# A graph layer in fp32r pairs on one core: another timetable for the products, the ReLU, the moves, and a new order of the last weights product

## The chip, the cores and the metric

The kernel runs on one core of one Trainium2 chip. The metric is device time in microseconds, the median of several runs. Engines are named as in the profile: PE is TensorE's matmuls (PEld its weight loads), DVE is VectorE, ACT is ScalarE, POOL is GpSimd, SP is SyncE, which here only issues DMAs.

## What is computed

The reference, cut to what matters, with x of 4096 x 256 and adj of 4096 x 4096, all float32:

```
h = maximum(layernorm(x), 0)
deg = sum(adj, axis=1) + 1e-05
h_neigh = (adj / deg) @ h
out = h_neigh @ W_neigh.T + b_neigh + h @ W_self.T + b_self
x = x + relu(out)
```

## The kernel before

The 4096 rows of the output are cut into 8 blocks of 512 rows (Q = 8; a block is q in the code). For each block the 4096 columns of adj are cut into 16 units of 256 columns (U = 16), so there are 128 units in all (S = 128), numbered by s in the order in which they are worked on. The first two blocks are interleaved, so that units 0 to 31 belong to blocks 0 and 1 in turns; from unit 32 on, block 2 has units 32 to 47, block 3 has 48 to 63, and so on. The text calls the second block the one with q = 1, whose products come at units 56 to 61 of the timetable.

Every matmul works on numbers split in two: adj_hi is adj rounded to fp32r, adj_lo is what is left, and likewise h_hi and h_lo, w_hi and w_lo, p_hi and p_lo. For a unit, SP loads 512 KB of adj into one of six buffers (adj_raw), ACT writes adj_hi (L315) and DVE writes adj_lo (L442) into a ring of four, and PE does twelve matmuls of 512 columns in three stages of four: h_hi with adj_hi, h_lo with adj_hi, h_hi with adj_lo (L652; L668 to L670 in the unit that closes a block). Both splits of unit s wait until PE has done unit s - 4, so neither engine can be more than four units ahead. DVE also adds adj into a running sum for the degrees (L458), unless GpSimd's DMAs do that (L244 to L256).

Once per block there is other work, and a timetable in units says where it stands in each engine's program. The numbers are lists, one entry for each block:

- square_at: DVE transposes the block's h_hi and, a unit later, h_lo in squares of 32 (turn_squares, L513). From two units after square_at on, ACT moves the squares to their places, 16 moves a block, moves[q] of them per unit (move_squares, L349). The moves of block q wait until the own product of block q - 1 has been done.
- own_at: behind this unit PE multiplies the block's own h by W_self (own_product, 24 matmuls, L702). ACT copies the result out three units later (take_own, L357 and L358); that waits for GpSimd's last addition of the block before, since both use the tile own. GpSimd adds the bias (L271).
- product_at: the finished sum over 16 units is split into p_hi (ACT, L369) and p_lo (DVE, L519).
- weigh_at: PE multiplies it by W_neigh (weigh, 24 matmuls, L724); one unit later PE sums the degrees (L714).
- Four and five units after weigh_at, DVE computes the reciprocal degrees and joins the rows (join_rows, four L540, into own). Then ACT does the ReLU (L373), GpSimd adds x (add_x, L277) and SP stores the block.
- fold_at, halves_at, flip_at, runs_at: the degree sums on DVE (L467, L477, L488, L494).

The last block has no units behind it. Its sum is closed in two halves (close_last, L684 to L686), with the degree matmul between them; then weigh_last (L737) does the weights product into four banks, DVE joins them one by one (L613), and the rows are stored in four parts.

What each engine does within one unit is in a fixed order: the split first, then what the timetable adds, with the lower block first. All engines run their own programs and wait on semaphores.

Of the kernel before, what the change touches and what calls it, by code (L numbers as in the profile page):

```python
# [22 lines left out]
def gnn_layer(nc, x, adj, wn, ws, bn, bs, out):  # L23
# [26 lines left out]

    own_at = [40, 56, 68, 79, 89, 98, 108, 123]
    weigh_at = [44, 60, 72, 83, 93, 102, 114, 130]


    square_at = [30, 48] + [o - 10 for o in own_at[2:]]
    moves = [2, 3] + [2] * (Q - 2)
    degrees_at = [w + 1 for w in weigh_at[:-1]]

    product_at = [31, 46, 62, 74, 85] + [last_unit[q] + 3 for q in range(5, Q)]


    fold_at = [30, 33] + [last_unit[q] + 1 for q in range(2, Q - 1)]
    halves_at = [(32, 35), (47, 48)]
    flip_at = [37, 51, 55, 66] + [last_unit[q] + 2 for q in range(4, Q - 1)]
    runs_at = [38, 52, 65, 77, 88] + [last_unit[q] + 4 for q in range(5, Q - 1)]

# [5 lines left out]
    with ExitStack() as ctx:  # L72
# [105 lines left out]
        def _(sp):  # L178
# [22 lines left out]
            for s in range(S):  # L201
                load_unit(s)
                if s in (2, 3, 4):
                    load_x(s)
                if s >= 7 and s % 2 == 1 and (s + 3) // 2 < PAIRS:
                    load_x((s + 3) // 2)
                if s == 9:
                    sp.dma_start(w_raw[:, :, 0, :], wn).then_inc(s_w, 16)
                if s == 11:
                    sp.dma_start(w_raw[:, :, 1, :], ws).then_inc(s_w, 16)  # L210
                if s == 13:
                    sp.dma_start(b_raw[:, 0, :], bn.broadcast_to([P, F])).then_inc(s_b, 16)
                    sp.dma_start(b_raw[:, 1, :], bs.broadcast_to([P, F])).then_inc(s_b, 16)
                for q in range(Q - 1):
                    if s == weigh_at[q] + 12:
                        store_rows(q)
# [7 lines left out]
        def _(pool):  # L224
# [58 lines left out]
            for n, cols in enumerate((slice(0, 1), slice(1, 2), slice(2, 4))):  # L283
                pool.wait_ge(s_var, n + 1)
                nc.gpsimd.tensor_tensor(rstd[:, cols], rstd[:, cols], consts[:, 1, 0:cols.stop - cols.start], ALU.pow) \
                  .then_inc(s_rstd, 1)
                if n == 0:
                    make_fold(1)
            for s in range(S):
# [9 lines left out]
                for q in range(Q):  # L299
                    if s == own_at[q] + 5 and q < Q - 1:  # L300
                        add_bias(q)
                    if s == weigh_at[q] + 7 and q < Q - 1:
                        add_x(q)
# [6 lines left out]
        def _(act):  # L310
# [69 lines left out]
            for s in range(1, S):  # L380
# [9 lines left out]
                for q in range(Q):  # L390
                    for n in range(16):
                        if s == square_at[q] + 2 + n // moves[q]:
                            move_squares(q, n)
                    if s == min(own_at[q] + 3, S - 1):
                        take_own(q)
                    if s == product_at[q]:
                        product_high(q)
                    if s == weigh_at[q] + 6:
                        relu(q)
# [8 lines left out]
        def _(dve):  # L408
# [158 lines left out]
            for s in range(3, S):  # L567
# [14 lines left out]
                for q in range(Q):  # L582
                    if s == square_at[q]:
                        turn_squares(q, 0)
                    if s == square_at[q] + 1:
                        turn_squares(q, 1)
# [35 lines left out]
        def _(pe):  # L622
# [106 lines left out]
            def weigh_last():  # L729

                pe.wait_ge(s_owned, Q)
                for k in range(KC):
                    pe.wait_ge(s_plo, 2 * (Q - 1) + k + 1)
                    for t in range(UI):
                        cols = slice(t * P, (t + 1) * P)
                        for n, (m, w) in enumerate(((p_hi, w_hi), (p_hi, w_lo), (p_lo, w_hi))):
                            last = nc.tensor.matmul(banks[:, TAIL[t], 0:F], m[:, k, cols], w[:, k, 0, :],  # L737
                                                    start=(k == 0 and n == 0), stop=(k == KC - 1 and n == 2))
                        if k == KC - 1:
                            last.then_inc(s_weighed, 1)  # L740
# [54 lines left out]
```

## Time and profile before

| what | value |
|---|---|
| median of 3 runs | 418.06 us (417.65 to 418.41) |
| the profiled execution's own time | 418.01 us |
| its span in the profile | 416.2 us |
| granted TensorE clock, mean | 1.00 |
| busy: PE, DVE, ACT, POOL | 406.3, 368.2, 263.9, 119.2 us |
| DMA | 92.38 MB, mean 222 GB/s |

The span is counted from the first instruction to the last; the execution's own time is 1.8 us more. Times in rows are microseconds from the span's start. A row of a timeline has the start, the time to the end of its last instruction, the engine, line and operation, and in brackets how long the engine was idle before it and who released it. Successive instructions of an engine overlap a little, so a row's busy time is somewhat more than the distance to the next start.

### The profile page before, as it was taken

The numbers are of one execution on the slowest core, as the hardware profiler recorded it, in microseconds if no ns is written. First come the engines' busy times: TensorE is split into PE (matmuls) and PEld (weight loads), VectorE is DVE, ScalarE is ACT, GpSimd is POOL, SyncE is SP. The second block draws the span as 40 slices with busy tenths as digits, with TensorE's granted clock in tenths as the row PEclk, the third lists the DMA queues.
The fourth block names the chain that finished last, engine by engine and source line by source line (L and its number), as shares of the span: only waits on it lengthen the run. The fifth ranks groups of instructions, "written<-read, shape, count | busy, mean of one in ns | idle before, by whom it ended". The sixth has DMA issues, their size and how long they took to land.

```text
span 416.2 us, 5653 instructions
## 1 busy us (share of the span) xinstructions
PE 406.3 (98%) x1941; PEld 337.4 (81%) x1941; DVE 368.2 (88%) x462; ACT 263.9 (63%) x345; POOL 119.2 (29%) x120
## 2 busy tenths in 40 slices
PE   8999999999999979999999989999999999999995
PEld 4788888887888867888888878888788888888885
DVE  5899989999999789999799886898997995998964
ACT  5687577639932449539846856765966973498411
POOL 4567677410103031030203041103304129103020
PEclk9999999999999999999999999999999999999999
DMA  8988999898999437877777686567775674965101
GB/s 296 405 289 326 326 285 316 251 254 244 274 270 265 142 104 256 233 191 217 241 251 201 194 228 193 197 204 199 207 251 203 185 231 131 322 198 196 52 0 50
DMA packets 27644, 92.38 MB, mean 222 GB/s; under 512 B 3040, under 2 KB 4576, under 8 KB 27616
## 3 DMA queue, kind: packets, MB, share of 16 engines
q1 hardware_dynamic: 22864, 75.77, 50.8%
q0 software_dynamic: 4320, 15.73, 19.7%
q10 hardware_dynamic: 432, 0.52, 0.4%
q8 instruction: 15, 0.25, 0.2%
q14 instruction: 13, 0.11, 0.1%
HBM read 87.82 MB, written 4.19 MB: 221 GB/s over the span
## 4 chain that ended last, share of the span: by engine, by line
PE 77%; DVE 12%; issue 5%; ACT 3%; DMA 3%; DVEq 0%; ACTq 0%
PE banks L652 61%; PE banks L702 6%; PE banks L724 5%; DVE total L458 4%; DVE adj_lo L442 3%; DMA x_sb<-x_in 3%; ACT adj_hi L315 2%; DVE shared L513 1%; PE banks L629 1%; PE banks L668 1%; PE banks L669 1%; PE banks L670 1%; DVE shared L540 1%; DVE stats L411 1%; ACT ht L349 0%
## 5 line engine op out<-in xcount | busy, mean ns | idle before, releaser
L442 DVE TENSOR_TENSOR adj_lo<-adj_raw,adj_hi 128x1024 fp32r<-128x1024 f32 x127 | 166.5, 1313 | 29.6 <-ACT adj_hi L315 28.7
L315 ACT ACTIVATE adj_hi<-adj_raw 128x1024 fp32r<-128x1024 f32 x127 | 133.1, 1058 | 25.5 <-PE banks L652 23.9
L652 PE MATMUL banks<-adj_hi,h_hi 128*128 128x512 f32 x472 | 128.7, 395 | 2.3 <-ACT adj_hi L315 1.7
L652 PE MATMUL banks<-adj_lo,h_hi 128*128 128x512 f32 x472 | 126.6, 390 | 0.7 <-DVE adj_lo L442 0.7
L652 PE MATMUL banks<-adj_hi,h_lo 128*128 128x512 f32 x472 | 126.5, 390 | 0.0
L458 DVE TENSOR_TENSOR total<-total,adj_raw 128x1024 f32<-128x1024 f32 x90 | 116.6, 1296 | 0.0
L652 PEld LDWEIGHTS banks<-adj_hi,h_hi 128*128 128x128 f32 x472 | 86.6, 188 | 22.6 <-ACT adj_hi L315 5.0
L652 PEld LDWEIGHTS banks<-adj_lo,h_hi 128*128 128x128 f32 x472 | 88.4, 188 | 19.9 <-DVE adj_lo L442 1.7
L652 PEld LDWEIGHTS banks<-adj_hi,h_lo 128*128 128x128 f32 x472 | 88.6, 188 | 19.0 <-DVE h_lo L434 0.2
L349 ACT ACTIVATE ht<-shared 32x512 fp32r<-32x512 f32 x128 | 80.7, 630 | 30.6 <-PE banks L702 14.5
L277 POOL TENSOR_TENSOR x_sb<-x_sb,shared 128x1024 f32<-128x1024 f32 x7 | 28.3, 4048 | 67.3 <-ACT shared L373 67.3
L256 POOL DMA_DIRECT2D total<-adj_in x12 | 10.3, 857 | 83.8 <-PE banks L652 83.6
L271 POOL TENSOR_TENSOR shared<-shared,b_sum 128x1024 f32<-128x1024 f32 x8 | 20.8, 2601 | 29.5 <-ACT shared L358 29.5
L318 ACT ACTIVATE shared<-x_sb,shift,rstd 128x256 f32<-128x256 f32 x32 | 17.5, 592 | 16.1 <-POOL shift L235 13.1
L369 ACT ACTIVATE p_hi<-banks 128x512 fp32r<-128x512 f32 x16 | 9.0, 595 | 26.1 <-PE banks L724 12.7
L244 POOL DMA_DIRECT2D shared<-adj_in x12 | 10.4, 896 | 51.6 <-DMA shared<-adj_in 42.7
L702 PE MATMUL banks<-w_hi,ht 128*128 128x256 f32 x128 | 24.3, 283 | 0.0
L373 ACT ACTIVATE shared<-shared 128x1024 f32<-128x1024 f32 x7 | 7.4, 1062 | 22.7 <-DVE shared L540 22.7
L702 PEld LDWEIGHTS banks<-w_hi,ht 128*128 128x128 f32 x128 | 20.5, 192 | 0.3
L357 ACT ACTIVATE shared<-banks 128x512 f32<-128x512 f32 x8 | 4.7, 592 | 23.1 <-PE banks L702 17.5
L702 PE MATMUL banks<-w_lo,ht 128*128 128x256 f32 x64 | 18.1, 283 | 0.0
L231 POOL TENSOR_TENSOR rstd<-rstd,consts 128x2 f32<-128x2 f32 x14 | 15.8, 1125 | 1.1
(76 smaller groups left out, 345.9 us busy)
## 6 DMA issues: line engine op xcount, KB each, us to landing
adj_raw<-adj_in SPq DMA_DIRECT2D x128, 512.0 KB, 4.6
total<-adj_in POOLq DMA_DIRECT2D x16, 512.0 KB, 5.5
shared<-adj_in POOLq DMA_DIRECT2D x14, 512.0 KB, 7.8
x_sb<-x_in SPq DMA_DIRECT2D x14, 256.0 KB, 7.0
rows_out<-x_sb SPq DMA_DIRECT2D x7, 512.0 KB, 3.1
rows_out<-x_sb SPq DMA_DIRECT2D x3, 128.0 KB, 1.9
x_sb<-x_in ACTq DMA_DIRECT2D x1, 256.0 KB, 5.8
shared<-w_neigh SPq DMA_DIRECT2D x1, 256.0 KB, 5.3
```

What stands on the lines that cost most here:

```text
L231: nc.gpsimd.tensor_tensor(rstd[:, cols], rstd[:, cols], consts[:, 1, :], ALU.pow).then_inc(s_rstd, 1)
L244: pool.dma_start(total_dma[:, q, :, :], adj[q, u, :, :, :], accum_op=ALU.add).then_inc(s_dadd[q], 16)
L271: nc.gpsimd.tensor_tensor(own[:, :, :], own[:, :, :], b_sum[:, :, :].broadcast_to([P, UI, F]), ALU.add) \
L277: nc.gpsimd.tensor_tensor(x_sb[:, rows, :], x_sb[:, rows, :], own[:, :, :], ALU.add).then_inc(s_final, 1)
L315: nc.scalar.activation(adj_hi[:, s % RING, :, :], adj_raw[:, s % RAW, :, :], ACT.Copy).then_inc(s_hi, 1)
L318: return nc.scalar.activation(slot, x_sb[:, t, :], ACT.Relu, bias=shift[:, t:t + 1], scale=rstd[:, t:t + 1])
L349: nc.scalar.activation(ht[feats, :, :, :, rows].rearrange("p l t k r -> p l (t k) r"), shared[rows, 0:low + 1:low, :].rearrange("p l (n f) ...
L442: nc.vector.tensor_tensor(adj_lo[:, r, :, :], adj_raw[:, s % RAW, :, :], adj_hi[:, r, :, :].bitcast(F32), ALU.subtract).then_inc(s_lo, 1)
L458: nc.vector.tensor_tensor(total[:, q % 2, :, :], total[:, q % 2, :, :], adj_raw[:, s % RAW, :, :], ALU.add).then_inc(s_add, 1)
L652: done = nc.tensor.matmul(banks[:, MAIN[q % 2][k], :], m[:, j, k * P:(k + 1) * P], part[:, r, a, :], start=(j == 0 and stage == 0), stop=F ...
L702: last = nc.tensor.matmul(banks[:, SMALL[t // 2], (t % 2) * F:(t % 2 + 1) * F], ht[:, part, t, k, :], w[:, k, 1, :], start=(k == 0 and n = ...
L724: last = nc.tensor.matmul(banks[:, SMALL[t // 2], (t % 2) * F:(t % 2 + 1) * F], m[:, k, cols], w[:, k, 0, :], start=(k == 0 and n == 0), s ...
```

## The change

Other units in the timetable: the own products of blocks 1 to 7 now stand 11 apart, but the last, 10, (58, 69, 80, 91, 102, 113, 123 in place of 56, 68, 79, 89, 98, 108, 123), the weights products four units behind them. The transposes, moves, p_hi and p_lo, folds and flips follow with them or have entries of their own. The moves of the second block are two per unit for eight units, where they were three per unit for six; its first transposes stand at unit 45 instead of 48, its second still at 49. The ReLU stands eight units behind the weights product instead of six, GpSimd's addition nine instead of seven, and the store 13 instead of 12. At the start GpSimd raises the second tile's variance to its power ahead of three fills of a constant (make_fold) instead of behind them. In the last weights product the p_hi matmuls of a half now come first for all four row tiles, and the p_lo matmuls behind them.

```diff
-    own_at = [40, 56, 68, 79, 89, 98, 108, 123]
-    weigh_at = [44, 60, 72, 83, 93, 102, 114, 130]
+    own_at = [40, 58, 69, 80, 91, 102, 113, 123]
+    weigh_at = [44, 62, 73, 84, 95, 106, 117, 130]
-    square_at = [30, 48] + [o - 10 for o in own_at[2:]]
-    moves = [2, 3] + [2] * (Q - 2)
+    square_at = [(30, 31), (45, 49)] + [(o - 10, o - 9) for o in own_at[2:]]
+    move_at = [32, 50] + [o - 8 for o in own_at[2:]]
-    product_at = [31, 46, 62, 74, 85] + [last_unit[q] + 3 for q in range(5, Q)]
+    product_at = [31, 46, 63, 75, 86] + [last_unit[q] + 3 for q in range(5, Q)]
-    fold_at = [30, 33] + [last_unit[q] + 1 for q in range(2, Q - 1)]
+    fold_at = [30, 33, 50] + [last_unit[q] + 1 for q in range(3, Q - 1)]
-    flip_at = [37, 51, 55, 66] + [last_unit[q] + 2 for q in range(4, Q - 1)]
-    runs_at = [38, 52, 65, 77, 88] + [last_unit[q] + 4 for q in range(5, Q - 1)]
+    flip_at = [37, 51, 55, 68, 82, 98, 114]
+    runs_at = [38, 52, 67, 78, 89, 100, 115]
...
-                    if s == weigh_at[q] + 12:
+                    if s == min(weigh_at[q] + 13, S - 1):
                         store_rows(q)
...
-                if n == 0:
+                if n == 1:
                     make_fold(1)
...
-                    if s == weigh_at[q] + 7 and q < Q - 1:
+                    if s == weigh_at[q] + 9 and q < Q - 1:
                         add_x(q)
...
-                        if s == square_at[q] + 2 + n // moves[q]:
+                        if s == move_at[q] + n // 2:
                             move_squares(q, n)
...
-                    if s == weigh_at[q] + 6:
+                    if s == weigh_at[q] + 8:
                         relu(q)
...
             def weigh_last():
                 pe.wait_ge(s_owned, Q)
+                pe.wait_ge(s_plo, 2 * (Q - 1) + 1)
                 for k in range(KC):
-                    pe.wait_ge(s_plo, 2 * (Q - 1) + k + 1)
+                    if k == KC - 1:
+                        pe.wait_ge(s_phi, 2 * Q)
                     for t in range(UI):
-                        cols = slice(t * P, (t + 1) * P)
-                        for n, (m, w) in enumerate(((p_hi, w_hi), (p_hi, w_lo), (p_lo, w_hi))):
-                            last = nc.tensor.matmul(banks[:, TAIL[t], 0:F], m[:, k, cols], w[:, k, 0, :],
-                                                    start=(k == 0 and n == 0), stop=(k == KC - 1 and n == 2))
+                        for n, w in enumerate((w_hi, w_lo)):
+                            nc.tensor.matmul(banks[:, TAIL[t], 0:F], p_hi[:, k, t * P:(t + 1) * P], w[:, k, 0, :],
+                                             start=(k == 0 and n == 0), stop=False)
+                    if k == KC - 1:
+                        pe.wait_ge(s_plo, 2 * Q)
+                    for t in range(UI):
+                        last = nc.tensor.matmul(banks[:, TAIL[t], 0:F], p_lo[:, k, t * P:(t + 1) * P], w_hi[:, k, 0, :],
+                                                start=False, stop=(k == KC - 1))
                         if k == KC - 1:
                             last.then_inc(s_weighed, 1)
```

ScalarE around unit 50. Before, from the p_hi copies of unit 46 on (adj_hi is the split of a unit, ht the moves, L373 the ReLU):

```order
L369 ACTIVATE p_hi<-banks 128x512 x2
L315 ACTIVATE adj_hi<-adj_raw 128x1024 x4
L373 ACTIVATE shared<-shared 128x1024
L349 ACTIVATE ht<-shared 32x16x32 x3
L315 ACTIVATE adj_hi<-adj_raw 128x1024
L349 ACTIVATE ht<-shared 32x16x32 x3
```

And in the changed kernel, from the same copies on:

```order
L369 ACTIVATE p_hi<-banks 128x512 x2
L315 ACTIVATE adj_hi<-adj_raw 128x1024 x4
L349 ACTIVATE ht<-shared 32x16x32 x2
L315 ACTIVATE adj_hi<-adj_raw 128x1024
L349 ACTIVATE ht<-shared 32x16x32 x2
L315 ACTIVATE adj_hi<-adj_raw 128x1024
L373 ACTIVATE shared<-shared 128x1024
L349 ACTIVATE ht<-shared 32x16x32 x2
```

The ReLU of block 0 has moved behind the splits of units 51 and 52, and two moves stand in each unit.

VectorE from the running sum of unit 48 (here a copy, L455) to the split of unit 51. Before (L513 the transposes, L477 and L467 the degree sums, L526 to L533 the degrees, L540 the joined rows):

```order
L455 COPY total<-adj_raw 128x1024
L513 STREAM_TRANSPOSE shared<-h_hi 128x512 x2
L477 TENSOR_TENSOR sums<-sums,shared 128x512
L467 TENSOR_TENSOR sums<-total 128x512
L526 TENSOR_TENSOR picked<-banks,in_quarter 128x16
...
L442 TENSOR_TENSOR adj_lo<-adj_raw,adj_hi 128x1024
L458 TENSOR_TENSOR total<-total,adj_raw 128x1024
L513 STREAM_TRANSPOSE shared<-h_lo 128x512 x2
L540 SCALAR_TENSOR_TENSOR shared<-banks,deg,shared 128x256 x4
L442 TENSOR_TENSOR adj_lo<-adj_raw,adj_hi 128x1024
```

The changed kernel there, one unit further:

```order
L455 COPY total<-adj_raw 128x1024
L477 TENSOR_TENSOR sums<-sums,shared 128x512
L526 TENSOR_TENSOR picked<-banks,in_quarter 128x16
...
L442 TENSOR_TENSOR adj_lo<-adj_raw,adj_hi 128x1024
L458 TENSOR_TENSOR total<-total,adj_raw 128x1024
L513 STREAM_TRANSPOSE shared<-h_lo 128x512 x2
L540 SCALAR_TENSOR_TENSOR shared<-banks,deg,shared 128x256 x4
L442 TENSOR_TENSOR adj_lo<-adj_raw,adj_hi 128x1024
L458 TENSOR_TENSOR total<-total,adj_raw 128x1024
L467 TENSOR_TENSOR sums<-total 128x512
L442 TENSOR_TENSOR adj_lo<-adj_raw,adj_hi 128x1024
```

The transposes of h_hi have gone ahead (to unit 45), and the fold L467 has gone behind the split and sum of unit 50.

ScalarE at the end, from the last two moves on. Before:

```order
L349 ACTIVATE ht<-shared 32x16x32 x2
L315 ACTIVATE adj_hi<-adj_raw 128x1024 x4
L357 ACTIVATE shared<-banks 128x512
L358 ACTIVATE shared<-banks 128x512
L315 ACTIVATE adj_hi<-adj_raw 128x1024
```

And changed:

```order
L349 ACTIVATE ht<-shared 32x16x32 x2
L315 ACTIVATE adj_hi<-adj_raw 128x1024 x3
L373 ACTIVATE shared<-shared 128x1024
L315 ACTIVATE adj_hi<-adj_raw 128x1024
L357 ACTIVATE shared<-banks 128x512
L358 ACTIVATE shared<-banks 128x512
```

The ReLU of block 6 (L373) used to stand at unit 120, among the moves, and now stands at unit 125, one split ahead of the copies of the last own product.

## Rows read from the trace of the kernel before

**Rows 1.** The page: busy time of each engine.

```profile
PE 406.3 (98%) x1941; PEld 337.4 (81%) x1941; DVE 368.2 (88%) x462; ACT 263.9 (63%) x345; POOL 119.2 (29%) x120
```

**Rows 2.** The chain that ended last: start, us, what.

```profile
123.03 10.91 PE banks L652 x48
133.94 2.89 PE banks L724 x24
...
173.72 2.87 PE banks L702 x24
...
283.18 2.89 PE banks L702 x24
...
297.90 2.86 PE banks L724 x24
```

**Rows 3.** Timeline of PE, 405 to 406.3 us: the degree matmul.

```profile
405.67 0.40 PE L714 MATMUL banks<-part,fold 128*128 128x16 f32 x2
```

**Rows 4.** Timeline of PE, 150 to 162 us: stages of units 50 and 51.

```profile
151.43 1.07 PE L652 MATMUL banks<-adj_hi,h_lo 128*128 128x512 f32 x4
152.91 1.20 PE L652 MATMUL banks<-adj_lo,h_hi 128*128 128x512 f32 x4 [0.42 <-DVE adj_lo L442]
155.78 1.19 PE L652 MATMUL banks<-adj_hi,h_hi 128*128 128x512 f32 x4 [1.67 <-ACT adj_hi L315]
```

**Rows 5.** Timeline of PE, 242 to 248 us: units 78 and 79.

```profile
244.64 1.07 PE L652 MATMUL banks<-adj_lo,h_hi 128*128 128x512 f32 x4
246.91 0.50 PE L668 MATMUL banks<-adj_hi,h_hi 128*128 128x512 f32 x1 [1.20 <-DVE adj_lo L442]
```

**Rows 6.** Timeline of ACT, 142 to 158 us: behind unit 50.

```profile
151.76 1.06 ACT L373 ACTIVATE shared<-shared 128x1024 f32<-128x1024 f32 x1 [8.08 <-DVE shared L540]
152.73 1.92 ACT L349 ACTIVATE ht<-shared 32x512 fp32r<-32x512 f32 x3
154.67 1.06 ACT L315 ACTIVATE adj_hi<-adj_raw 128x1024 fp32r<-128x1024 f32 x1
```

**Rows 7.** Timeline of ACT, 238 to 246 us: the ReLU ahead of unit 79.

```profile
241.28 1.06 ACT L373 ACTIVATE shared<-shared 128x1024 f32<-128x1024 f32 x1 [2.77 <-DVE shared L540]
```

**Rows 8.** Timeline of ACT, 279 to 292 us: moves of block 5.

```profile
286.15 1.29 ACT L349 ACTIVATE ht<-shared 32x512 fp32r<-32x512 f32 x2 [4.21 <-PE banks L702]
```

**Rows 9.** Timeline of DVE, 142 to 160 us: transposes, fold, split of unit 50.

```profile
143.53 1.30 DVE L513 STREAM_TRANSPOSE shared<-h_hi 128x512 f32<-128x512 f32 x2
...
145.32 0.68 DVE L467 TENSOR_TENSOR sums<-total 128x512 f32<-128x512 f32 x1
...
151.64 1.21 DVE L442 TENSOR_TENSOR adj_lo<-adj_raw,adj_hi 128x1024 fp32r<-128x1024 f32 x1
```

**Rows 10.** Timeline of DVE, 391 to 415 us: the last joins.

```profile
411.07 1.66 DVE L613 SCALAR_TENSOR_TENSOR shared<-banks,deg,shared 128x256 f32<-128x256 f32 x4 [0.81 <-PE banks L737]
```

**Rows 11.** Timeline of POOL, 290 to 420 us: two of its 15 large additions.

```profile
291.98 2.45 POOL L271 TENSOR_TENSOR shared<-shared,b_sum 128x1024 f32<-128x1024 f32 x1 [6.77 <-ACT shared L358]
...
341.66 10.16 POOL L277 TENSOR_TENSOR x_sb<-x_sb,shared 128x1024 f32<-128x1024 f32 x1 [0.78 <-ACT shared L373]
```

**Rows 12.** Timeline of DVE, 289 to 297 us: beside the first of these.

```profile
292.09 3.42 DVE L458 TENSOR_TENSOR total<-total,adj_raw 128x1024 f32<-128x1024 f32 x1
```

**Rows 13.** Timeline of DVE, 127 to 140 us: p_lo behind a weights product.

```profile
137.48 1.29 DVE L519 TENSOR_TENSOR p_lo<-banks,p_hi 128x512 fp32r<-128x512 f32 x2 [2.42 <-ACT p_hi L369]
```

**Rows 14.** Timeline of ACT, 388 to 414 us: unit 125 and the last copy.

```profile
389.39 1.06 ACT L315 ACTIVATE adj_hi<-adj_raw 128x1024 fp32r<-128x1024 f32 x1 [1.66 <-PE banks L652]
...
397.64 0.60 ACT L357 ACTIVATE shared<-banks 128x512 f32<-128x512 f32 x1 [4.47 <-PE banks L702]
```

**Rows 15.** Timeline of DVE, 391 to 415 us: unit 126, the reduction.

```profile
394.74 1.21 DVE L458 TENSOR_TENSOR total<-total,adj_raw 128x1024 f32<-128x1024 f32 x1
...
404.93 0.69 DVE L494 TENSOR_REDUCE part<-shared 128x16 f32<-128x512 f32 x1
```

**Rows 16.** The chain that ended last, 405 to 416.2 us: last weights.

```profile
408.90 2.05 PE banks L737 x15
```

More of the change, by code:

```diff
@@ L582, in _ @@
                 for q in range(Q):
-                    if s == square_at[q]:
+                    if s == square_at[q][0]:
                         turn_squares(q, 0)
-                    if s == square_at[q] + 1:
+                    if s == square_at[q][1]:
                         turn_squares(q, 1)
```

## The prediction

> **What bounds the kernel now.** I read the shares of busy time first: TensorE is busy 98% of 416.2 us, the others less [rows 1]. So the question is how much of TensorE's span is more than its matmuls need. The chain that ended last gives the unit prices: four units of the adjacency (48 matmuls) take 10.91 us, so 2.73 each; an own product (L702) 2.87 or 2.89; a weights product (L724) 2.86 or 2.89 [rows 2]. Between fixed points of that chain the excess can be counted. Units 45 to 56 run from the end of the first weights product (133.94 + 2.89 = 136.83) to the next own product at 173.72. That is 36.89 us for 12 units, which need 32.7, and a degree matmul, whose row in the last block has 0.40, part of it overlapped: 3.9 us too much [rows 2, 3]. Units 90 to 93 run from 283.18 + 2.89 = 286.07 to 297.90, 11.83 us where 10.91 do: 0.9 too much [rows 2]. A third place is unit 79.
>
> Next I read TensorE's timeline at these places, with the releaser in brackets. In unit 50 the third stage (adj_lo) starts 1.48 us after the second instead of 0.91, waiting for DVE; unit 51 starts 2.87 after that, waiting for ACT [rows 4]. In unit 79 the close starts at 246.91, 2.27 after a stage of 0.91, so 1.36 late, and with the slow first matmul behind a stop (0.50 us long) 1.5 [rows 5]. ScalarE says why. At unit 50 it sat idle for 8.08 us in front of the ReLU (L373), waiting for VectorE's joined rows (L540); then come three moves in 1.92, and only then adj_hi at 154.67 [rows 6]. It then has three moves (1.92) and one adj_hi (1.06) per unit, about 3.05 against TensorE's 2.73, so TensorE runs at ScalarE's pace until the moves end: that is the rest of the 3.9. At unit 79 it is the ReLU again (2.77 idle) [rows 7]. In the nineties the moves of block 5 (from unit 90) wait 4.21 for the own product behind unit 89, since the squares' buffer must be free; ScalarE comes out one unit ahead, with no lead [rows 8].
>
> **The change, part by part.** *Second block, units 45 to 57.* VectorE's order loses two things ahead of unit 50: the h_hi transposes (row 1.30, 1.2 from start to start) move to unit 45, where VectorE soon waits for the first weights product anyway, and the fold (0.6) moves behind unit 50. So adj_lo of unit 50, which started at 151.64, starts 1.8 earlier and ends at 151.05 [rows 9]. TensorE wants it at 151.43 + 0.91 = 152.34: the 0.57 is gone [rows 4]. ScalarE no longer waits for the joined rows first. Its moves need the h_lo transposes, which end near 148.4: adj_lo of unit 50 now starts at 149.85, and ahead of it stand the four joined rows, 1.5 (L613, their like in the last block, has 1.66 for four) [rows 10]. Two moves are 1.3 and one adj_hi 1.06, so 2.4 a unit, under TensorE's 2.73; adj_hi of unit 51 ends near 150.8 in place of 155.73, wanted at 152.34 + 0.91 = 153.2 [rows 6]. So the wait for ACT goes, and so does the slow stretch behind it.
>
> What is late next: the GpSimd addition. It follows the ReLU, which now ends at 148.4 + three units' share (two moves, adj_hi, two moves, adj_hi, ReLU) = 154.2. VectorE is then in the running sum of unit 51 (153.8 to 155.05), followed by a transpose. A GpSimd addition shuts out the two-input additions of VectorE: with one from 291.98 to 294.43, VectorE's L458 took 3.42 instead of 1.22 and ended 1.1 after it [rows 11, 12]. So GpSimd gets in at 155.05, needs about 2.3 (that row has 2.45 with its start), and adj_lo of unit 52, due to end at 156.8, ends at 157.3 + 1.1 = 158.4. TensorE wants it at 152.34 + 2 x 2.73 = 157.8. That is 0.6, 0.1 for the restart, and 0.2 to 0.3 more in unit 53, where a reduction is queued behind it: 1.0. Gain here 3.9 - 1.0 = 2.9.
>
> *ReLU at eight units behind the weights product, everywhere.* It now stands three units behind the join in VectorE's order, not one, so ScalarE reaches it with the rows ready, and unit 79 keeps its adj_hi. The cover is the ring: ScalarE is at most four units ahead. Price of the 1.06 itself: nothing, it has 0.3 a unit and the pauses at each product. Gain 1.5. *Own products 11 apart.* The moves of a block now begin three units behind the previous own product, where in the nineties it was one; ScalarE has adj_hi of three units done when it is released. The lead covers the moves: gain 0.9. If it were gone, 0.3 a unit for eight units, 2.4, would be the price. The second weights product, two units later, is followed by p_hi, p_lo and then unit 64, whose bank they free: in the second block p_lo was done at 138.77, 1.94 behind the product's end at 136.83 [rows 2, 13], and one unit of 2.73 lies between, so some 0.8 to spare: 0. Stores one unit later on SP's queue stand ahead of loads whose data is wanted several units later: 0. GpSimd's second power ahead of three fills at the start: the first matmuls already run on the first tile, 0, at best 0.3. DMAs of GpSimd are issued when the counter of units allows; those now in front of an addition have the rest of a unit to spare: 0.
>
> *Last block, the ReLU.* The weights product of block 6 goes from 114 to 117, so the ReLU falls to unit 125, one unit ahead of the copy of the last own product (L357), which needs GpSimd's addition to be finished. Before, that copy started at 397.64, on its matmuls alone. Now: adj_hi of unit 125 ends at 390.45, ReLU at 391.5, addition from then on [rows 14]. VectorE is in additions without a pause until 395.95 [rows 15]. What does GpSimd do then? The row of 10.16 us at 341.66, beside which VectorE ran its additions one after another without a pause, says that it is shut out until VectorE pauses [rows 11]. So it runs from 395.95 to 398.2; I take 0.2 off, since VectorE will be a little earlier: the copy starts at 398.0, 0.35 late. Behind it are adj_hi and adj_lo of the last unit, the fold, flip and reduction that end at 405.62; the degree matmul starts at 405.67, with no slack [rows 3, 15]. Cost 0.35, ends 0 and 0.6.
>
> The Trainium skill ("SBUF — State Buffer", Who interferes with whom) says that the one of the two that issues first has the shared ports for its whole instruction, and the other is fully blocked. By that GpSimd would enter at the next boundary, 392.5, be done by 394.8, and the 0.35 would be nothing. The row of 291.98 agrees, the row of 10.16 does not.
>
> *Last weights, in parts.* Before, the first row tile was complete with the third matmul of the second half, the fifteenth of all, which ended at 410.95, and L613 started at 411.07. Now it is complete with the ninth: six more at 0.12 (2.89 / 24) is 0.72 later, less the gap that goes (fifteen took 2.05 where 1.80 do), since only the low parts wait for p_lo now [rows 2, 16]. The four L613 are back to back (1.66 in all) and the tail behind them is a chain, so all of 0.45 is lost [rows 10]. Ends 0.3 and 0.6.
>
> **Sum**, against the profiled execution's own 418.01 (span 416.2, 1.8 around it; the median of the runs is 418.06, the same within 0.05): - 2.9 - 1.5 - 0.9 + 0.35 + 0.45 = - 4.5, so 413.5.
>
> **Rivals.** The unit of most of them is the 2.2 or so by which a GpSimd addition can hold up VectorE.
> A, as summed: 413.5, range 412.6 to 414.4. Chance 0.47.
> B, the last addition enters at the next boundary (the rule above): 413.5 - 0.35 = 413.15. For it speaks the row at 291.98, against it that at 341.66. 0.15.
> C, the addition at unit 52 costs nothing, since VectorE is a bit earlier or it slips into a pause: 413.5 - 1.0 = 412.5. The 1.0 us between 156.8 and 157.8 speaks for it, the length of the addition against. 0.11.
> D, one more addition falls where VectorE has no lead (units 72 and 80 have the least, some 1 us): 413.5 + 2.2 = 415.7. 0.16.
> E, it does not do what it says: ScalarE, free of the ReLU, waits in the copy of the own product for the later addition, and the stalls stay near 418.0. There was such a wait ahead of L357, but now the two stand at least one unit apart, and the copy waits for its matmuls anyway. 0.05.
> F, slower: with ScalarE's waits gone, VectorE has no pauses in which GpSimd's 15 additions hide, and they come to stand on the path one by one. At 2.2 each, two beyond the sum (417.9) use up the gain; three give 420.1. Against it: VectorE is busy 368.2 us and 15 x 2.2 makes 401, still under TensorE's 410 [rows 1]. 0.06.
>
> **How the numbers follow.** Within 0.2% (0.8 us, about what a measurement of this kernel can tell) is E. Faster: A to D, 0.89; same 0.05; slower 0.06. The range reaches from C less half a microsecond, 412.0, to D, 415.9.
>
> **What would show it.** After: no wait of ACT for L540 over 1 us at the second block; third stages of units 50 and 51 on time, one stop of 0.5 to 1 at unit 52 released by DVE adj_lo, with a POOL addition just ahead; unit 79 closes with no stop; the weights product at unit 95 about 5.3 us ahead of the old time. The copy L357 of the last block near 0.35 behind its matmuls, released by POOL; L613 0.45 later against the end of the closing matmuls. Wrong it would be by a stop with ACT or DVE as releaser at a place not named here, or by moves of 0.63 that still fill ScalarE at a unit's price over 2.73.

## The result and the profile after

The changed kernel takes 416.03 us (median of 20 runs, 414.52 to 418.05) beside 417.62 for the kernel before (20 runs, 416.73 to 419.72): ratio 0.996, interval 0.9947 to 0.9974. It is 1.6 us faster, where 4.5 were forecast, and lies 0.1 above the range that was given (412.0 to 415.9). Its profiled execution took 416.73 us with a span of 414.9, 1.3 less than the 416.2 of before. The page's busy times:

```profile
PE 404.4 (97%) x1941; PEld 337.3 (81%) x1941; DVE 373.4 (90%) x462; ACT 264.4 (64%) x345; POOL 120.4 (29%) x120
```

DVE does the same 462 instructions and is busy 5.2 us longer [rows 1]: some of them are held up more than before. TensorE's timeline shows where that matters. A unit has three stages of four matmuls, 0.91 apart, and the third one needs adj_lo.

```profile
153.43 1.07 PE L652 MATMUL banks<-adj_hi,h_hi 128*128 128x512 f32 x4
...
157.06 1.07 PE L652 MATMUL banks<-adj_hi,h_lo 128*128 128x512 f32 x4
158.66 1.20 PE L652 MATMUL banks<-adj_lo,h_hi 128*128 128x512 f32 x4 [0.54 <-DVE adj_lo L442]
...
218.71 1.07 PE L652 MATMUL banks<-adj_hi,h_lo 128*128 128x512 f32 x4
219.96 1.19 PE L652 MATMUL banks<-adj_lo,h_hi 128*128 128x512 f32 x4 [0.19 <-DVE adj_lo L442]
...
221.91 1.07 PE L652 MATMUL banks<-adj_hi,h_lo 128*128 128x512 f32 x4
223.41 1.20 PE L652 MATMUL banks<-adj_lo,h_hi 128*128 128x512 f32 x4 [0.44 <-DVE adj_lo L442]
224.71 1.21 PE L652 MATMUL banks<-adj_hi,h_hi 128*128 128x512 f32 x4
...
243.44 1.07 PE L652 MATMUL banks<-adj_lo,h_hi 128*128 128x512 f32 x4
244.35 0.39 PE L668 MATMUL banks<-adj_hi,h_hi 128*128 128x512 f32 x1
...
295.91 1.07 PE L652 MATMUL banks<-adj_lo,h_hi 128*128 128x512 f32 x4
297.43 0.50 PE L668 MATMUL banks<-adj_hi,h_hi 128*128 128x512 f32 x1 [0.45 <-DVE adj_lo L442]
```

Unit 51 (from 153.43) is on time: the 0.57 by which the third stage of unit 50 was late and the 1.67 of waiting behind it are gone [rows 4]. Unit 52 waits once (158.66). Unit 79 closes 0.91 behind its neighbour (244.35), without the stop of [rows 5]. New are units 71 to 73 (219.96, 223.41, 224.71 start 0.34, 0.59 and 0.39 later than 0.91 behind the row ahead) and the close of unit 95 (297.43).

Below, "late" is what a unit's end is behind the end of the unit before it beyond 2.72 us (and beyond 2.9 for a product and 0.25 for a degree matmul between them). Only lateness of 0.06 or more is listed:

| place | before | after |
|---|---|---|
| units 1 to 32 | 1.28 | 2.12 |
| units 50 to 55 | 3.99 | 0.99 (units 52, 53) |
| units 71 to 73 | 0 | 1.65 |
| unit 79 | 1.50 | 0 |
| units 91 and 93 | 0.94 | 0 |
| unit 95 | 0 | 0.74 |
| all units, smaller amounts included | 7.78 | 5.56 |
| degree matmul behind the end of unit 125 | 2.60 | 3.71 |
| first L613 behind the degree matmul | 5.40 | 5.89 |

Unit 1 ended 0.67 earlier, so 7.78 - 5.56 + 0.67 - 1.11 - 0.49 = 1.3, the difference of the spans. GpSimd's and VectorE's timelines say what stands behind the new rows. GpSimd:

```profile
154.43 3.10 POOL L277 TENSOR_TENSOR x_sb<-x_sb,shared 128x1024 f32<-128x1024 f32 x1 [0.28 <-ACT shared L373]
...
209.19 2.90 POOL L277 TENSOR_TENSOR x_sb<-x_sb,shared 128x1024 f32<-128x1024 f32 x1 [6.83 <-ACT shared L373]
...
216.43 2.39 POOL L271 TENSOR_TENSOR shared<-shared,b_sum 128x1024 f32<-128x1024 f32 x1 [2.91 <-ACT shared L358]
...
281.35 6.46 POOL L277 TENSOR_TENSOR x_sb<-x_sb,shared 128x1024 f32<-128x1024 f32 x1
...
292.45 2.69 POOL L271 TENSOR_TENSOR shared<-shared,b_sum 128x1024 f32<-128x1024 f32 x1
...
388.58 7.18 POOL L277 TENSOR_TENSOR x_sb<-x_sb,shared 128x1024 f32<-128x1024 f32 x1 [21.12 <-ACT shared L373]
```

VectorE at the same times, and in the last block:

```profile
155.81 2.80 DVE L442 TENSOR_TENSOR adj_lo<-adj_raw,adj_hi 128x1024 fp32r<-128x1024 f32 x1
...
208.02 0.70 DVE L488 STREAM_TRANSPOSE shared<-sums 128x512 f32<-128x512 f32 x1
208.65 1.18 DVE L442 TENSOR_TENSOR adj_lo<-adj_raw,adj_hi 128x1024 fp32r<-128x1024 f32 x1
209.75 3.43 DVE L458 TENSOR_TENSOR total<-total,adj_raw 128x1024 f32<-128x1024 f32 x1
...
216.59 3.31 DVE L442 TENSOR_TENSOR adj_lo<-adj_raw,adj_hi 128x1024 fp32r<-128x1024 f32 x1
...
286.69 2.21 DVE L442 TENSOR_TENSOR adj_lo<-adj_raw,adj_hi 128x1024 fp32r<-128x1024 f32 x1
...
292.27 3.96 DVE L458 TENSOR_TENSOR total<-total,adj_raw 128x1024 f32<-128x1024 f32 x1
...
392.30 1.21 DVE L458 TENSOR_TENSOR total<-total,adj_raw 128x1024 f32<-128x1024 f32 x1
397.93 2.58 DVE L442 TENSOR_TENSOR adj_lo<-adj_raw,adj_hi 128x1024 fp32r<-128x1024 f32 x1 [4.42 <-ACT adj_hi L315]
...
409.78 1.66 DVE L613 SCALAR_TENSOR_TENSOR shared<-banks,deg,shared 128x256 f32<-128x256 f32 x4 [1.29 <-PE banks L743]
```

Four of these additions of GpSimd (154.43, 209.19, 216.43, 292.45) stretch one VectorE instruction each from 1.2 to between 2.8 and 4.0 us, the one of 281.35 stretches one to 2.21. Two of them, 7.2 us apart, stand ahead of units 71 to 73. Two more stand ahead of unit 95 (281.35, which ends at 287.81, and 292.45). The last one is the other way round: GpSimd begins at 388.58, VectorE goes on with its additions one behind the other to 393.51, and only then does GpSimd get through, 2.26 later. ScalarE's copy of the last own product waits for that:

```profile
395.86 0.60 ACT L357 ACTIVATE shared<-banks 128x512 f32<-128x512 f32 x1 [5.58 <-POOL x_sb L277]
```

Its matmuls were done at 394.71, 1.15 us before it. In the kernel before it waited for the matmuls alone [rows 14], and started 0.04 behind them. So the copy is 1.11 late, and the degree matmul with it. "The copy is late" means below what it starts behind its matmuls beyond that 0.04.

### The profile page after: what moved, and what is told of

Its sections match the earlier page's. It is cut to its first block, busy times and chain, and to the rows that moved or that the text cites. A ratio compares the mean times of both kernels' runs of the same rounds, so it can differ in the third digit from the quotient of the medians.

```text
span 414.9 us, 5653 instructions
## 1 busy us (share of the span) xinstructions
PE 404.4 (97%) x1941; PEld 337.3 (81%) x1941; DVE 373.4 (90%) x462; ACT 264.4 (64%) x345; POOL 120.4 (29%) x120
## 4 chain that ended last, share of the span: by engine, by line
PE 62%; DVE 21%; issue 8%; DMA 3%; ACT 3%; POOL 2%; DVEq 0%; ACTq 0%; SPq 0%; POOLq 0%
PE banks L652 50%; DVE total L458 8%; DVE adj_lo L442 6%; PE banks L724 5%; PE banks L702 3%; DMA x_sb<-x_in 3%; ACT adj_hi L315 2%; POOL x_sb L277 2%; DVE shared L513 1%; DVE shared L540 1%; PE banks L668 1%; DVE stats L411 1%; PE banks L669 1%; PE banks L670 1%; PE banks L738 0%
## 5 line engine op out<-in xcount | busy, mean ns | idle before, releaser
L442 DVE TENSOR_TENSOR adj_lo<-adj_raw,adj_hi 128x1024 fp32r<-128x1024 f32 x127 | 171.7, 1355 | 17.8 <-ACT adj_hi L315 17.3
L458 DVE TENSOR_TENSOR total<-total,adj_raw 128x1024 f32<-128x1024 f32 x90 | 114.0, 1267 | 0.0
L277 POOL TENSOR_TENSOR x_sb<-x_sb,shared 128x1024 f32<-128x1024 f32 x7 | 30.6, 4373 | 39.0 <-ACT shared L373 39.0
L256 POOL DMA_DIRECT2D total<-adj_in x12 | 10.3, 858 | 96.7 <-PE banks L652 96.7
L519 DVE TENSOR_TENSOR p_lo<-banks,p_hi 128x512 fp32r<-128x512 f32 x16 | 10.4, 681 | 11.1 <-ACT p_hi L369 11.0
L253 POOL DMA_DIRECT2D total<-adj_in x4 | 2.4, 596 | 53.9 <-PE banks L652 33.0
```

Source lines behind the costliest of these rows:

```text
L277: nc.gpsimd.tensor_tensor(x_sb[:, rows, :], x_sb[:, rows, :], own[:, :, :], ALU.add).then_inc(s_final, 1)
L442: nc.vector.tensor_tensor(adj_lo[:, r, :, :], adj_raw[:, s % RAW, :, :], adj_hi[:, r, :, :].bitcast(F32), ALU.subtract).then_inc(s_lo, 1)
L458: nc.vector.tensor_tensor(total[:, q % 2, :, :], total[:, q % 2, :, :], adj_raw[:, s % RAW, :, :], ALU.add).then_inc(s_add, 1)
L519: nc.vector.tensor_tensor(p_lo[:, k, :], banks[:, MAIN[q % 2][k], :], p_hi[:, k, :].bitcast(F32), ALU.subtract).then_inc(s_plo, 1)
```

## The experiments

All were timed in turn with the kernel before on the same chip. A result is given as the median in us, and in brackets its ratio to the kernel before with the interval of the ratio. Line numbers move by a few where an edit adds lines. P is the theory that GpSimd's additions took the missing gain.

**1 and 2. Additions of two columns, in the changed kernel and in the kernel before.**

```diff
-                nc.gpsimd.tensor_tensor(own[:, :, :], own[:, :, :], b_sum[:, :, :].broadcast_to([P, UI, F]), ALU.add) \
+                nc.gpsimd.tensor_tensor(own[:, 0, 0:2], own[:, 0, 0:2], b_sum[:, 0, 0:2], ALU.add) \
...
-                nc.gpsimd.tensor_tensor(x_sb[:, rows, :], x_sb[:, rows, :], own[:, :, :], ALU.add).then_inc(s_final, 1)
+                nc.gpsimd.tensor_tensor(x_sb[:, q * UI, 0:2], x_sb[:, q * UI, 0:2], own[:, 0, 0:2], ALU.add).then_inc(s_final, 1)
```

> The changed kernel, with GpSimd's 15 large additions cut to two columns of one tile (the bias and x are left out of nearly all the output). Theory P (the additions hold the ports against VectorE, and these hold-ups ate the gain): the late units 52 and 53 (1.0 us in the profile after), 71 to 73 (1.65), 95 (0.7) are on time and the degree matmul of the last block is no longer 1.1 late, so 4.4 less: 416.0 - 4.4 = 411.6. Rival Q (the new timetable leaves ScalarE or VectorE without a lead at these places, the additions are only near by): the stalls stay and the time is 415 or more.

> The kernel before with the same cut (bias and x left out). Theory P: the stalls of before hang on waits of ScalarE, so only parts of them go: 0.9 at unit 79, 0.8 at unit 93, 0.3 at unit 51: 417.6 - 2.0 = 415.6. Then the change alone, with the additions out of the way, is worth 415.6 - 411.6 = 4.0, near the 4.5 forecast. Rival Q: both gain alike, and the change stays worth 1.6.

Measured: changed kernel 411.12 (0.9854, 0.9827 to 0.988), kernel before 415.01 (0.9955, 0.9935 to 0.9975), beside 417.39. In the first, no unit behind unit 32 is late. So the rest of the change is worth 3.9 us (415.01 - 411.12); the additions cost 2.4 before (417.39 - 415.01) and 4.3 to 4.9 after (415.46, from run 12, or 416.03, less 411.12). In the second, unit 79 was late by 0.66 in place of 1.50, unit 93 by 0.32 in place of 0.86: in before, 0.84 and 0.54 of these stops came from additions, not from ScalarE. The 0.3 that was expected back at unit 51 did not come (1.94 late in place of 1.98). With 0.14 at the degree matmul the profiles place 1.5 of the 2.4; where the rest lies isn't shown. The tiny last addition of the first of these runs, GpSimd and then VectorE:

```profile
384.54 4.38 POOL L277 TENSOR_TENSOR x_sb<-x_sb,shared 128x2 f32<-128x2 f32 x1 [23.33 <-ACT shared L373]
```

```profile
387.64 1.22 DVE L458 TENSOR_TENSOR total<-total,adj_raw 128x1024 f32<-128x1024 f32 x1
```

Two columns took 4.38 us. They end at 388.92, 0.06 behind VectorE's last addition (388.86). So what is refused there is the entry, to two columns as to 1024.

**3 and 4. The ReLU two units later alone, and all but that.** The third is the kernel before with 8, 9 and 13 units for ReLU, addition and store; the fourth the changed kernel with 6, 7 and 12.

```diff
-                    if s == weigh_at[q] + 6:
+                    if s == weigh_at[q] + 8:
```

> The kernel before with the ReLU at eight units, the addition at nine and the store at 13 behind the weights product, all else as before. Theory P: the 1.5 at unit 79 goes; at unit 50 ScalarE waits for the transposes until 150.2 instead of the join until 151.8, 1.5 of the 3.9 go; the additions stand elsewhere and can cost 0 to 2: 415 to 417, about 415.5. Rival Q (the ReLU's place is worth nothing, the own products' spacing made the gain): 417.6.

> The changed kernel with the ReLU back at six, the addition at seven and the store at 12 units. Theory P: the additions come two units earlier, so the one of block 1 does not meet the bias of block 2 in front of unit 71, and the last addition is long done before the copy of the last own product: 1.65 and 1.1 come back, but ScalarE waits for the join again at 50 and 80 (up to 2): 414 to 416, about 415. Rival Q: 416 to 418, the ReLU's waits come back in full and nothing is won.

Measured: 418.50 (1.0028, 1.0013 to 1.0043) and 416.32 (0.9979, 0.9961 to 0.9997). Both expectations for the third missed. Its profile has unit 79 on time, as forecast, but units 53, 92, 93 and 102 are late by 1.99, 1.19, 1.77 and 1.71. TensorE, GpSimd and VectorE at units 92 and 93 of the third:

```profile
290.46 1.20 PE L652 MATMUL banks<-adj_lo,h_hi 128*128 128x512 f32 x4 [0.28 <-DVE adj_lo L442]
...
294.94 1.21 PE L652 MATMUL banks<-adj_lo,h_hi 128*128 128x512 f32 x4 [0.99 <-DVE adj_lo L442]
```

```profile
285.71 2.48 POOL L277 TENSOR_TENSOR x_sb<-x_sb,shared 128x1024 f32<-128x1024 f32 x1 [5.23 <-ACT shared L373]
289.45 3.21 POOL L271 TENSOR_TENSOR shared<-shared,b_sum 128x1024 f32<-128x1024 f32 x1 [1.26 <-ACT shared L358]
```

```profile
285.85 3.42 DVE L458 TENSOR_TENSOR total<-total,adj_raw 128x1024 f32<-128x1024 f32 x1
289.20 1.21 DVE L442 TENSOR_TENSOR adj_lo<-adj_raw,adj_hi 128x1024 fp32r<-128x1024 f32 x1
290.33 3.41 DVE L458 TENSOR_TENSOR total<-total,adj_raw 128x1024 f32<-128x1024 f32 x1
```

The addition of block 3 and the bias addition of block 4 now come 3.7 us apart and hold VectorE for 2.2 each. So the ReLU's place sets where the addition behind it falls, and by itself the ReLU's move made the kernel 1.1 us slower.

The fourth had unit 79 on time too, with the ReLU where it was: the new units of the products do that also. But its time missed theory P's range as well (414 to 416), and what P gives back came only in part. Units 72 and 73 were late by 0.76 in all, unit 69 by 0.37, unit 51 by 1.28, and units 94 and 95 by 1.84. The copy was as late as in the changed kernel, 1.11, though GpSimd's last addition began earlier:

```profile
384.62 10.16 POOL L277 TENSOR_TENSOR x_sb<-x_sb,shared 128x1024 f32<-128x1024 f32 x1 [18.15 <-ACT shared L373]
```

Nor did rival Q hold as it stands, since the ReLU's wait at unit 79 cost nothing.

**5. Only the bias addition of block 2 small** (two columns of one row tile; it stands at 216.43 in the profile after).

```diff
+                rows = UI if q != 2 else 1
+                cols = F if q != 2 else 2
...
+                nc.gpsimd.tensor_tensor(own[:, 0:rows, 0:cols], own[:, 0:rows, 0:cols],
+                                        b_sum[:, :, 0:cols].broadcast_to([P, rows, cols]), ALU.add).then_inc(s_ownb, 1)
```

> The changed kernel, with GpSimd's bias addition of block 2 alone cut to two columns of one row tile (its bias is left out of that block's output). Theory P1: block 1's addition of x and block 2's bias fall on VectorE one behind the other just ahead of units 71 to 73, with 2.2 each and only one of them covered; with the second gone the 1.65 there goes, the rest of the profile stays: 416.0 - 1.65 = 414.4. Rival: the copy of the own product waits too long for the addition of x (the tile own), so ScalarE is what is late at 72 and 73; then at least 1 us of stall stays there and the time is 415.5 or more.

Measured: 414.44 (0.9913, 0.9883 to 0.9944) beside 417.93, as expected. Units 71 to 73 were on time, here the second and third stage of unit 72:

```profile
219.87 1.07 PE L654 MATMUL banks<-adj_hi,h_lo 128*128 128x512 f32 x4
220.77 1.07 PE L654 MATMUL banks<-adj_lo,h_hi 128*128 128x512 f32 x4
```

**6, 7 and 8. The last block.** Run 6 copies the last own product into another part of the buffer (`shared[:, 0]`), so that the copy needn't wait for GpSimd. Run 7 puts the ReLU of block 6 back to six units behind its weights product, and its addition to seven. Run 8 has the last weights product in its old order. All three do the whole computation.

```diff
-                if q >= 1:
+                if 1 <= q < Q - 1:
...
+                own = own_last if q == Q - 1 else own_all
```

```diff
-                    if s == weigh_at[q] + 8:
+                    if s == weigh_at[q] + (8 if q < Q - 2 else 6):
```

> The changed kernel, with the last own product copied into another buffer (free by then), so that the copy L357 no longer waits for GpSimd's last addition of x. Nothing is left out. Theory P2: that wait is the whole of what the degree matmul is late by; the copy starts on its matmuls, the degree matmul 2.6 behind unit 125's end instead of 3.7, time 416.0 - 1.1 = 414.9. Rival: VectorE is late by itself (it is shut out by the bias addition at its last split, with whatever start), and at most 0.3 comes back.

> The changed kernel, with the ReLU of block 6 at six and its addition at seven units behind the weights product, so two units earlier. Theory P3: GpSimd is shut out while VectorE runs additions without a pause, which is until unit 126's sum whatever the start, so the copy of the last own product is as late as before (about 1.1) and the time stays at 416.0. Rival P3', as forecast (the ReLU's place one unit ahead of the copy is the cost, GpSimd gets in at the next boundary): the 1.1 goes, 414.9.

> The changed kernel, with the last weights product in the old order. Forecast: L613 starts 5.4 behind the degree matmul instead of 5.9, all else alike: 416.0 - 0.5 = 415.5. Rival: the new order costs nothing, since the later rows are then complete sooner: 416.0.

Measured, beside 417.93: 415.12 (0.9939, 0.9916 to 0.9963), 415.42 (0.9943, 0.9921 to 0.9964), 415.13 (0.9935, 0.9912 to 0.9958). These medians are too close to each other to tell the edits apart, so the profiles decide. In the sixth the copy is 0.04 behind its matmuls, not late, and the degree matmul 2.60 behind unit 125, 1.11 less. In the seventh the addition starts earlier and gains nothing. GpSimd, and the last VectorE addition before its pause:

```profile
383.34 10.16 POOL L277 TENSOR_TENSOR x_sb<-x_sb,shared 128x1024 f32<-128x1024 f32 x1 [18.15 <-ACT shared L373]
```

```profile
390.03 1.22 DVE L458 TENSOR_TENSOR total<-total,adj_raw 128x1024 f32<-128x1024 f32 x1
```

It ends at 393.50 with the copy 1.12 late, as in the changed kernel: what counts is VectorE's next pause, not where the ReLU stands. In the eighth the first L613 is 5.41 behind the degree matmul in place of 5.89: 0.48.

**9. Only the addition to x of block 1 small** (two columns of one row tile, 209.19 in the profile after).

```diff
+                part = slice(q * UI, q * UI + 1) if q == 1 else rows
+                cols = 2 if q == 1 else F
```

> The changed kernel with the addition to x of block 1 (L277, 209.19 to 212.09 in the profile after) cut to two columns of one row tile; the output lacks that sum. Question: why are units 71 to 73 1.65 us late in the changed kernel? Theory L (lead): VectorE has room for one GpSimd addition there, and the late units come from two of them within 7.3 us (209.19 and 216.43), each of which costs VectorE 2.1 to 2.2 us. Then with the first one gone the second one is covered, and units 71 to 73 are on time, as they were with the second one gone: 416.0 - 1.65 = 414.4, and the profile lacks late units between 69 and 74. Rival M: the second addition alone is what hurts, since it meets VectorE in the transposes of block 3, where there is no lead whatever came before: then units 71 to 73 stay 1.2 to 1.7 late and the time is near 416.0. Under both the late unit 95 (0.74) and the last block (copy 1.12 late) stay as they are.

Measured: 413.91 (0.9916, 0.9893 to 0.994), 1.55 less than the changed kernel beside it (run 12). TensorE in unit 71, and VectorE:

```profile
218.53 1.07 PE L655 MATMUL banks<-adj_hi,h_lo 128*128 128x512 f32 x4
219.44 1.07 PE L655 MATMUL banks<-adj_lo,h_hi 128*128 128x512 f32 x4
```

```profile
217.66 2.20 DVE L445 TENSOR_TENSOR adj_lo<-adj_raw,adj_hi 128x1024 fp32r<-128x1024 f32 x1
```

The second addition still stretches VectorE's split of a unit, by 1.0, and no unit between 69 and 74 is late (unit 95 is, by 0.73, as expected). Taking away either of the two heals all of units 71 to 73 (run 5 took the other). M falls: one addition is covered by VectorE's lead there, two 7.2 us apart are not.

**10, 11 and 12. Repairs together, and the changed kernel again.** Run 10 has the edits of 6 and 8. Run 11 adds to that:

```diff
+                if q == 2:
+                    pool.wait_ge(s_used, 74)
```

> The changed kernel with the two edits in the last block of the experiments before: the last own product copied to another part of the buffer, so that it needn't wait for GpSimd's last addition, and the last weights product in its old order. The whole computation is done. By the profiles these are worth 1.11 and 0.48 us and touch different places, so they should add up: 1.6 less than the changed kernel run beside it, 414.4 if that is 416.0. If they don't add, one of the two wasn't on the path, and it is 1.1 or less.

> As the run with both repairs of the last block, and GpSimd's bias addition of block 2 waits until TensorE is done with unit 73 (227.8 in the profile after, in place of 216.43). The whole computation is done. TensorE is then in the weights product behind unit 73, and VectorE comes to its operations on PSUM (the low parts of the product, 231.77), where GpSimd can get in. Theory L: the two additions are now far apart, each covered by VectorE's lead, and units 71 to 73 are on time: 414.4 - 1.65 = 412.8. It falls if the delayed addition only makes other units late (74 to 80), or if the accumulating loads that GpSimd issues behind it (228.07 in the profile after) come late: then near 414.4.

> The changed kernel as it is, beside the other three on the same chip, so that they can be compared with it and not only with the kernel before: 416.0, with units 71 to 73 1.65 late and unit 95 0.74 late in its profile, if those are a property of the program and not of one execution. If the late places differ in this profile, the shares read from single profiles are uncertain by that much.

Measured, beside 417.39: 413.42 (0.9899, 0.9876 to 0.9922), 413.87 (0.992, 0.9894 to 0.9947) and 415.46 (0.9948, 0.9927 to 0.9969). Run 10 does the whole computation, and is 2.0 us faster than the changed kernel and 4.0 faster than the kernel before. In its profile the copy is 0.04 behind its matmuls and the first L613 5.44 behind the degree matmul: the two repairs add up.

Run 11 gave nothing more. Its late addition, VectorE beside it, and TensorE at unit 79:

```profile
224.19 3.31 POOL L275 TENSOR_TENSOR shared<-shared,b_sum 128x1024 f32<-128x1024 f32 x1 [12.76 <-PE banks L657]
```

```profile
225.27 3.31 DVE L447 TENSOR_TENSOR adj_lo<-adj_raw,adj_hi 128x1024 fp32r<-128x1024 f32 x1
...
240.50 1.22 DVE L447 TENSOR_TENSOR adj_lo<-adj_raw,adj_hi 128x1024 fp32r<-128x1024 f32 x1
```

```profile
239.71 1.07 PE L657 MATMUL banks<-adj_lo,h_hi 128*128 128x512 f32 x4
241.76 0.50 PE L673 MATMUL banks<-adj_hi,h_hi 128*128 128x512 f32 x1 [0.99 <-DVE adj_lo L447]
```

Units 71 to 73 were on time, but unit 79 was late by 1.33: most of the 1.6 that went came back there. VectorE carried the 2.1 us without a pause through its next splits to the next place where its lead is short: the stop was only put off, one of the two ways to fail that the expectation names.

Run 12's profile has units 71, 72, 73 and 95 late by 0.47, 0.74, 0.40 and 0.74, nearly to the hundredth as in the first profile, and the copy 1.11. Behind unit 32 only unit 52 differs much, 1.77 in place of 0.83. TensorE, and VectorE well ahead of it:

```profile
158.19 1.20 PE L652 MATMUL banks<-adj_lo,h_hi 128*128 128x512 f32 x4 [1.47 <-DVE adj_lo L442]
```

```profile
140.89 0.69 DVE L477 TENSOR_TENSOR sums<-sums,shared 128x512 f32<-128x512 f32 x1 [0.94 <-DMA shared<-adj_in]
```

In that execution VectorE waited 0.94 for a partial sum that GpSimd's queue had loaded, and unit 52 was 0.94 later. Unit 52 has nothing to spare; this is one source of the changed kernel's spread, 3.5 us over 20 runs.

## Why the prediction was wrong

Right in direction, too large in size; by its own steps:

- *Second block, 2.9.* Right: 3.99 fell to 0.99, so 3.0. The named stop at unit 52, released by adj_lo with a GpSimd addition ahead, is there.
- *Unit 79, 1.5.* Right in size, in part by luck. ScalarE's wait was only half of the cause: 0.84 of the stop came from an addition at the same place (run 2). And the ReLU's move, to which the sum gives the 1.5, isn't what was needed: with the ReLU where it was the stop goes too (run 4), and the move alone made the kernel 1.1 slower (run 3). The prediction puts the ReLU's own 1.06 at nothing, and prices the addition that moves with it only at unit 52 and in the last block. Run 4 at 416.32 beside 416.03 or 415.46 with the move doesn't show a gain clear of the noise.
- *Nineties, 0.9.* The stop went, but 0.74 of it stands at unit 95 now. The prediction laid all of it to the moves, though [rows 11, 12] show an addition holding VectorE right there, and run 2 gives 0.54 of the 0.86 at unit 93 to additions. Net 0.2.
- *Last weights, 0.45.* Right: 0.49 and, undone, 0.48.
- *The ReLU in the last block, 0.35.* The mechanism was right (shut out till VectorE pauses), the size 1.11. The failed piece is "I take 0.2 off, since VectorE will be a little earlier". TensorE was 2.89 earlier at unit 125, VectorE's last additions only 2.44 (393.51 against 395.95 [rows 15]). So against TensorE they were 0.45 later, not 0.2 earlier, and 0.1 more lies between GpSimd's end and the copy's start.
- *The step that failed most:* the sum has one term for one addition, at unit 52, and leaves the others at nothing. Rival D had that, "one more addition falls where VectorE has no lead (units 72 and 80 have the least, some 1 us)", at 415.7 with a chance of 0.16. It happened at units 71 to 73, for 1.65, and once more at unit 95, for 0.74. That the additions are behind both is shown by run 1, where both are on time; at unit 95 none was taken away alone. D's picture was wrong in one point: at units 71 to 73 one addition would have been covered, it takes two close together (runs 5 and 9).

From -4.5 to the -1.3 of the profiles: 1.65 at units 71 to 73, 0.74 at unit 95, 0.76 in the last block, 0.17 in the first units, less 0.1 or so of small terms. So at unit 96 the changed kernel was some 3 us ahead, where the prediction has 5.3. The 0.17 needn't be an effect of the change: in the profiles of the changed kernel and its variants units 1 to 32 are late by 0 to 2.1 us in all. Rival B, that GpSimd enters at the next boundary, falls for the last block (run 7), and F was right in kind: the additions cost 2.4 before and 4.3 to 4.9 now.

The Trainium skill ("SBUF — State Buffer", Who interferes with whom) says that the issue order decides which of the two blocks. The traces agree where GpSimd begins beside a transpose of VectorE, the next addition then being held (216.59). Where GpSimd comes while VectorE is in a row of additions, both outcomes are there. For the last addition of x in the changed kernel and its variants VectorE was next every time, past three boundaries between additions in run 1, and past six in run 7 (7.9 us, 10.16 less 2.26); at 209.19, where GpSimd began in the middle of an addition, it was GpSimd at the next boundary.

One thing goes with this in the profiles. At 209.19 the addition that GpSimd met was VectorE's first behind a transpose (208.65). In the profile after, GpSimd got in at once or at the next boundary wherever it met the first two-input instruction behind a pause or another kind of instruction and more of them followed back to back (209.19, 256.50, 320.78, 364.99). Where it met a later one of such a row (244.53, 281.35, 388.58) it was kept out until VectorE paused or came to a transpose; the exception is 292.45, only 0.18 behind the start of the second. Over all fourteen profiles, which mostly repeat these places, GpSimd got in 48 times of 48 at a first one, and was kept out 32 times of 44 at a later one. By this count the last addition, the fourth of its row, would be kept out, as it was. No run tested it by moving an addition from one to the other.

## What to carry to other kernels

Removing waits of one engine moves the work that hid in them: list, for each operation that shares a resource with the nearly full engine, where it falls afterwards and how far it is from the one ahead of it, and price each, not only the first. Lateness that a full engine can't make up is carried to the next place without lead, so moving one such operation later was worth nothing here, where the engine made no pause in between (run 11). At the end of a program look for a copy that waits for a slow engine only because a buffer is shared: another part of the buffer was worth 1.1 us here.

## What the chip showed that was not expected

- A GpSimd addition of 128 x 2 elements took 4.38 us beside back-to-back VectorE additions, and one of 128 x 1024 took 10.16; with the way free the latter took 2.4 (from VectorE's pause to its end 2.26).
- A held VectorE addition ended 1.1 us behind GpSimd's (209.75 + 3.43 = 213.18, against 209.19 + 2.90 = 212.09), so this one costs VectorE 2.2, near its whole length. The others that are shown from the profile after cost it 1.0 to 2.7.
